# Score products of causal cross attention and self attention on 32 rows, two at a time; one bank for all projections

## The diff under test

A score in c0 and s1 now contracts over the 32 rows of its pair of heads. The products of two pairs are issued one after the other into two of four banks, and in c0 the two mask products after both. The keys keep two masked copies in place of eight. The projections, the transposes of x and the output projection share one bank in place of two; the projections are placed at other units, the queries and keys of the second half in the batch before. The loop takes one batch in each turn. In c1 the score is as before; the single bank, the placement and the loop hold for it too.

```diff
     TURNED = 2 * GROUP
     LAG = 1 if top else 2
-    AHEAD = 2 if top else 3
+    AHEAD = 2 if top else 4
...
         qT = core.sb(f"{tag}_qT", [P, KC, S])
-        kz = core.sb(f"{tag}_kz", [P, KC, 2 if top else NH // KC, S])
+        kz = core.sb(f"{tag}_kz", [P, KC, 2, S])
...
-        j_bank = [core.ps(f"{tag}_j{n}") for n in range(2)]
+        j_bank = core.ps(f"{tag}_j")
...
 
-        def s_bank(n, u):
-
-            return s_banks[(UNITS * n + u) % AHEAD]
+        assert UNITS % AHEAD == 0
+
+        def s_bank(u):
+
+            return s_banks[u % AHEAD]
 
...
 
-            body(0, 0, True, False)
-            assert (B - 2) % AHEAD == 0
-            with engine.Fori(STEP, last_base - AHEAD * STEP + 1, AHEAD * STEP) as i:
-                for n in range(AHEAD):
-                    body(i + n * STEP if n else i, (n + 1) % AHEAD, False, False)
-            body(last_base, (B - 1) % AHEAD, False, True)
+            body(0, True, False)
+            with engine.Fori(STEP, last_base - STEP + 1, STEP) as i:
+                body(i, False, False)
+            body(last_base, False, True)
...
                         for t in range(QT):
-                            last = nc.tensor.transpose(j_bank[1][:, k * S + t * P:k * S + (t + 1) * P],
+                            last = nc.tensor.transpose(j_bank[:, k * S + t * P:k * S + (t + 1) * P],
...
-                def project_q(j, m):
+                def project_qk(j, m):
 
                     if m == 0:
                         pe.wait_ge(xT_ready, j + STEP)
                         if cross:
                             pe.wait_ge(cT_loaded, j + STEP)
-                        wait_reuse(pe, norm.summed, j - STEP)
                     else:
                         pe.wait_ge(v_ready, j + HALF)
                     for k in range(KC):
-                        nc.tensor.matmul(j_bank[m][:, 0:S], w.wq[:, k * D + m * P:k * D + (m + 1) * P],
+                        nc.tensor.matmul(j_bank[:, 0:S], w.wq[:, k * D + m * P:k * D + (m + 1) * P],
                                          xT[:, k, :], start=k == 0, stop=k == KC - 1)
-
-                def project_k(j, m):
-
                     for k in range(KC):
-                        last = nc.tensor.matmul(j_bank[m][:, S:2 * S], w.wk[:, k * D + m * P:k * D + (m + 1) * P],
+                        last = nc.tensor.matmul(j_bank[:, S:2 * S], w.wk[:, k * D + m * P:k * D + (m + 1) * P],
                                                 cT[:, k, :], start=k == 0, stop=k == KC - 1)
...
-                def project_v(j, m, t):
-
-                    if m == 1 and t == 0:
-                        pe.wait_ge(q_ready, j + STEP)
-                        pe.wait_ge(k_ready, j + STEP)
...
-
-                def score(i, n, u):
+                def project_v(j, m):
+
+                    pe.wait_ge(q_ready, j + (m + 1) * HALF)
+                    pe.wait_ge(k_ready, j + (m + 1) * HALF)
+                    for t in range(QT):
+                        for k in range(KC):
...
+                    last.then_inc(v_ps, HALF)
+
+                def ready_to_score(i, u):
 
                     m, qt, j = unit(u)
-                    if u % HALF == 0:
-                        pe.wait_ge(q_ready, i + u + HALF)
-                    if qt == 0 and (not top or j == 0):
-                        pe.wait_ge(k_ready, i + u // HALF * HALF + (HALF if top else 2 * j + 2))
+                    if qt == 0 and j == 0:
+                        pe.wait_ge(q_ready, i + u // HALF * HALF + HALF)
+                        pe.wait_ge(k_ready, i + u // HALF * HALF + HALF)
                     wait_reuse(pe, s_read, i + u + 1 - AHEAD)
+
+                def products(u):
+
+                    m, qt, j = unit(u)
                     seen = keys(qt) * P
-                    out = fold(s_bank(n, u)[:, :], 2)[:, :, 0:seen]
-                    if top:
-                        rows = slice(32 * j, 32 * j + 32)
-                        moving = kz[rows, m, :, 0:seen]
-                    else:
-                        rows = slice(0, P)
-                        moving = kz[:, m, 2 * j:2 * j + 2, 0:seen]
-                    last = nc.tensor.matmul(out, qT[rows, m, qt * P:(qt + 1) * P], moving,
+                    rows = slice(32 * j, 32 * j + 32)
+                    return nc.tensor.matmul(fold(s_bank(u)[:, :], 2)[:, :, 0:seen],
+                                            qT[rows, m, qt * P:(qt + 1) * P], kz[rows, m, :, 0:seen],
                                             start=True, stop=not causal)
+
+                def mask(u):
+
+                    _, qt, _ = unit(u)
+                    out = fold(s_bank(u)[:, :], 2)[:, :, qt * P:(qt + 1) * P]
+                    return nc.tensor.matmul(out, g.ident16[:, :], g.causal16[:, :, :], start=False, stop=True)
+
+                def score(i, u):
+                    ready_to_score(i, u)
+                    products(u).then_inc(s_ps, 1)
+
+                def score_two(i, u):
+
+                    ready_to_score(i, u)
+                    ready_to_score(i, u + 1)
+                    first = products(u)
+                    second = products(u + 1)
                     if causal:
-
-                        last = nc.tensor.matmul(out[:, :, qt * P:(qt + 1) * P], g.ident16[:, :],
-                                                g.causal16[:, :, :], start=False, stop=True)
-                    last.then_inc(s_ps, 1)
+                        first = mask(u)
+                        second = mask(u + 1)
+                    first.then_inc(s_ps, 1)
+                    second.then_inc(s_ps, 1)
...
                         pe.wait_ge(ctx_ready, i + STEP)
+                        pe.wait_ge(v_ready, i + STEP if isinstance(i, int) and i == last_base else i + 2 * STEP)
                     for k in range(KC):
                         piece = ctxT[:, k, qt * P:(qt + 1) * P]
...
                 pe.wait_ge(val_zeroed, 1)
-                project_q(0, 0)
-                project_k(0, 0)
-                project_v(0, 0, 0)
-                project_v(0, 0, 1)
...
+                project_qk(0, 0)
+                project_v(0, 0)
+                project_qk(0, 1)
+                if top:
+                    for u in range(AHEAD):
+                        score(0, u)
+                else:
+                    for u in range(0, AHEAD, 2):
+                        score_two(0, u)
...
+                def body(i, first, last):
                     for u in range(UNITS):
                         if u + AHEAD < UNITS or not last:
-                            score(i, n, u + AHEAD)
+                            if top:
+                                score(i, u + AHEAD)
+                            elif u % 2 == 0:
+                                score_two(i, u + AHEAD)
                         behind(i, first, u)
-                        if u == 1:
-                            project_q(i, 1)
-                        if u == 2:
-                            project_k(i, 1)
-                        if u in (4, 5) and not first:
-                            tail(i - STEP, u - 4)
-                        if u in (7, 8):
-                            project_v(i, 1, u - 7)
+                        if u == 3:
+                            project_v(i, 1)
+                        if u in (5, 6) and not first:
+                            tail(i - STEP, u - 5)
+                        if u == 7 and not last:
+                            turn_x(i + STEP)
                         if u == 9 and not last:
-                            turn_x(i + STEP)
-                        if u == 10 and not last:
-                            project_q(i + STEP, 0)
+                            project_qk(i + STEP, 0)
                         if u == 11 and not last:
-                            project_k(i + STEP, 0)
-                        if u in (12, 13) and not last:
-                            project_v(i + STEP, 0, u - 12)
+                            project_v(i + STEP, 0)
+                        if u == 13 and not last:
+                            project_qk(i + STEP, 1)
...
                     last.then_inc(q_ready, HALF)
-                    if top:
-                        for h in range(2):
-                            last = nc.scalar.activation(kz[:, m, h, :], j_bank[m][:, S:2 * S], ACT.Identity,
+                    for h in range(2):
+                        if top:
+                            last = nc.scalar.activation(kz[:, m, h, :], j_bank[:, S:2 * S], ACT.Identity,
                                                         bias=bk[:, m, h:h + 1], scale=g.pair_mask[:, h:h + 1])
-                        last.then_inc(k_ready, HALF)
-
-                def key_rows(j, m, pair):
-
-                    if pair == 0:
-                        act.wait_ge(qk_ps, j + (m + 1) * HALF)
-                        wait_reuse(act, s_ps, j + (m - 1) * HALF)
-                    for h in (2 * pair, 2 * pair + 1):
```

(140 more changed lines are left out.)

## The program it belongs to

```python
# layer 0, cross attention (c0): causal
scores = einsum('bhqd,bhkd->bhqk', qh, kh) / sqrt(16)
scores = where(tril(ones), scores, -inf)
out = einsum('bhqk,bhkd->bhqd', softmax(scores), vh) @ Wo.T
# layer 1, self attention (s1)
scores = einsum('bnqd,bnkd->bnqk', q, k) / sqrt(256)
out = einsum('bnqk,bnkd->bnqd', softmax(scores), v)
# layer 1, cross attention (c1): the 32 largest scores of a row alone
top_scores, top_idx = top_k(scores, 32)
out = einsum('bhqk,bhqkd->bhqd', softmax(top_scores), v[top_idx]) @ Wo.T + bo
x = layernorm(x + out)        # after each
```

## Where the time went without the edit

| | us |
|---|---|
| time, median of 3 (2407.0 to 2408.85) | 2408.8 |
| span of the profiled execution | 2405.3 |
| PE busy | 1962.5 (82%) |
| DVE busy | 1547.6 (64%) |
| ACT busy | 999.3 (42%) |
| POOL busy | 920.3 (38%) |

### Its profile

The page is one execution under the profiler, slowest core; times in us unless marked ns, Lnnn a source line. Parts: engine busy times, 40 slices in busy tenths (PEclk is TensorE's granted clock), DMA queues, the critical chain, the costliest instruction groups (busy, mean ns, idle before and its releaser), DMA issues. The chain is left out here.

```text
span 2405.3 us, 41541 instructions
## 1 busy us (share of the span) xinstructions
PE 1962.5 (82%) x9684; PEld 1288.8 (54%) x9685; DVE 1547.6 (64%) x5012; ACT 999.3 (42%) x3189; POOL 920.3 (38%) x1140
## 2 busy tenths in 40 slices
PE   1988999759999739999588788887998865999990
PEld 1775666536767526666344444444444443767670
DVE  1454566444444356676599999999999954444445
ACT  0116666311111126767366666666666631111110
POOL 0333444212222125555355555545555530232321
PEclk7999999779999869999666666666656657999995
DMA  9000000210000154000000000000000021111103
GB/s 338 34 0 10 10 10 9 105 36 33 33 33 33 40 200 146 2 0 0 27 6 1 6 5 1 5 5 1 5 1 5 1 80 55 33 33 33 33 28 109
DMA packets 57896, 92.89 MB, mean 39 GB/s; under 512 B 5968, under 2 KB 47760, under 8 KB 57232
## 3 DMA queue, kind: packets, MB, share of 16 engines
q1 hardware_dynamic: 39072, 60.39, 7.2%
q0 software_dynamic: 7488, 20.46, 2.6%
q10 hardware_dynamic: 11184, 10.49, 1.4%
HBM read 74.81 MB, written 16.52 MB: 38 GB/s over the span
## 5 line engine op out<-in xcount | busy, mean ns | idle before, releaser
L747 PE MATMUL c_s<-c_kz,c_qT 32*128 32x512 f32 (+2 forms) x512 | 317.3, 710 | 20.0 <-ACT c_prob L908 18.0
L1518 ACT ACTIVATE e_hid<-e_raw 128x512 f32<-128x512 f32 x156 | 98.3, 630 | 529.9 <-DVE e_raw L1548 529.9
L1034 DVE MATCH_REPLACE8 c_rest<-c_top,c_rest 128x256 f32<-128x256 f32 x768 | 307.7, 407 | 1.1 <-issue 0.4
L664 POOL TENSOR_TENSOR c_prob<-c_prob,c_inverse 128x512 f32<-128x512 f32 (+1 forms) x256 | 238.3, 933 | 149.8 <-DVE c_inverse L1004 139.8
L763 PE MATMUL c_t<-ident,c_prob 128*128 128x128 f32 x896 | 185.3, 336 | 131.9 <-POOL c_prob L664 131.8
L763 PEld LDWEIGHTS c_t<-ident,c_prob 128*128 128x128 f32 x896 | 123.5, 168 | 313.6 <-POOL c_prob L664 257.0
L1468 PE MATMUL e_u<-w_up,e_xgT 128*128 x624 | 285.3, 601 | 1.9 <-DVE e_xgT L1528 1.4
L1030 DVE MAX8 c_top<-c_rest 128x8 f32<-128x256 f32 x768 | 285.2, 412 | 0.8 <-DVE c_top L1030 0.7
L1489 PE MATMUL e_yb<-w_down,e_hidT 128*128 x1248 | 282.5, 380 | 1.1 <-DVE e_hidT L1536 1.1
L780 PE MATMUL c_o<-c_probT,c_val 128*32 128x128 f32 x1792 | 247.2, 341 | 0.9 <-DVE c_probT L1012 0.8
L1489 PEld LDWEIGHTS e_yb<-w_down,e_hidT 128*128 128x128 f32 x1248 | 231.7, 191 | 30.2 <-issue 2.5
(11 more groups left out here) (252 smaller groups left out, 3682.0 us busy)
## 6 DMA issues: line engine op xcount, KB each, us to landing
w_up<-in_L_up SPq DMA_DIRECT2D x16, 1024.0 KB, 13.8
w_down<-in_L_down SPq DMA_DIRECT2D x16, 1024.0 KB, 12.2
r_bias_up<-in_L_b_up SPq DMA_DIRECT2D x2, 4096.0 KB, 18.8
k_rows<-ys ACTq DMA_DIRECT2D x32, 256.0 KB, 2.8
c_cT<-in_ctxT SPq DMA_DIRECT2D x16, 256.0 KB, 2.6
x_rows<-x_all SPq DMA_DIRECT2D x2, 2048.0 KB, 8.4
x_all<-in_x SPq DMA_DIRECT2D x1, 2048.0 KB, 8.9
e_bias_down<-in_L_b_down SPq DMA_DIRECT2D x2, 1024.0 KB, 4.7
```

The lines of the kernel that those rows point to most:

```text
L664: nc.gpsimd.tensor_tensor(slot[:, :, 0:n], slot[:, :, 0:n], spread(inverse[:, u % PROBS, :], n, 2), ALU.mult)\
L747: last = nc.tensor.matmul(out, qT[rows, m, qt * P:(qt + 1) * P], moving, start=True, stop=not causal)
L1034: last = nc.vector.match_replace(rest[:, u % 2, r % 2, h, :], top8[:, u % 2, h, r, :], src[h], NEG)
L1518: nc.scalar.activation(hid[:, c * 512:(c + 1) * 512], raw[:, c * 512:(c + 1) * 512], func)\
```

## Expected

It took TensorE, busy 28 to 29 of 30 us in c0 and s1, to set the pace. Of at most 122 us saved on scores it counted half, 61 us, giving 2348 us, between 2305 and 2390.

## Timing with the edit

Slower: a run takes 13.7% more time than it did.

The changed kernel takes 2737.18 us (2723.61 to 2756.5, 4 runs) against 2408.46 us: 1.137 times the time before, 95% interval 1.1323 to 1.1421, or 329 us more.

What follows compares the result with a forecast made beforehand.

Steps and rivals of the forecast that it cites:

- from a cheaper product to a shorter time: In c0 and s1, TensorE sets the pace, so cheaper score products shorten the kernel; 61 us counted.
- half of the products' saving: Score products of c0 and s1: of 122 us at most, 61 us counted as gained.
- the other half: The uncounted half of the 122 us, taken to hold row switches and TensorE's waiting for the single projection bank.
- switches of rows: TensorE changing between 32 and 128 rows; put within the uncounted half, with no size of its own.
- TensorE waiting in line while ScalarE empties the single projection bank: TensorE held up at the one projection bank; put within the uncounted half, with no size of its own.
- The saving on ScalarE's key copies: ScalarE loses three quarters of its masked key copies, about 16 us per 95 us of s1, off the path.
- The step on the products themselves: In c0 and s1, two products on different groups of 32 rows work side by side; a score could cost half.
- the prediction's upper bound: Scores at half cost would save 68 us in s1, 33 and 21 in c0: 122 us at most.
- a fall of the clock: A thinner TensorE load lets the clock fall as in c1, where it is 0.65; part of the strongest other side.
- the other side: Row groups do not overlap or the clock falls; handoffs add some 30 us, 2440 us; slower given 0.08.
- The row that the prediction gave for a thin load: The profile row of c1 with clock 0.65, cited for a thinner TensorE load letting the clock fall.
- there the change only moves projections, and I expect nothing: In c1, which is VectorE's at 29.8 of 30 us, no effect on time was expected.

## Afterwards

### Why the prediction was wrong

Forecast were 2348 us, 61 us less than before; measured were 2737 us, 329 us more.

The main cause of the measured outcome is the place of the pair of score products in TensorE's line. Some terms first: a unit u is two heads and one of two tiles of queries, a pair is the products of two units, and the exponentials of the units go through four buffers, the slots. At unit u the pair of u+4 and u+5 waits for ScalarE's exponentials of unit u+1, where a single product had waited for those of u, and it stands ahead of TensorE's transposes of u-2. Those transposes free the slot for the exponentials of u+2, and VectorE must copy them out before it takes the maxima of u+3; the next pair waits for the exponentials of u+3. So TensorE, ScalarE and VectorE took turns: two units took 6.9 us of the self attention where they had taken 4.1, and TensorE idled 112 us of 439 there for the exponentials ahead of its score products, where it had idled 11 of 264. With nothing changed but the transposes, and the weighted sums that follow them, issued ahead of the pair, the kernel took 2526 us, 211 us less. With one product at a time in the place of the pair it took 2551 us. Twice the slots alone did nothing (2739 us), as VectorE's order held back the exponentials of u+3 all the same; with its maxima taken a unit earlier too it took 2607 us.

The step of the prediction that failed is the one from a cheaper product to a shorter time. It took TensorE's busy time as what sets the pace of the two stages, counted half of the products' saving (61 us), and put all waiting within the other half, naming the switches of rows and "TensorE waiting in line while ScalarE empties the single projection bank". The wait of the products for the exponentials, 4.3 us in its rows of the self attention, got no price for the new order; the runs showed it at 112 us in that stage. The prediction never followed which unit a product waits for: four banks looked like more room than three, but handed out in pairs, ahead of the transposes, they gave less. The saving on ScalarE's key copies was called off the path, but ScalarE's exponentials are what the pair came to wait for. (The 95 us of self attention in the same sentence are some 107, from 1050 us to the last transposes at 1157; no term of the sum uses them.)

The step on the products themselves was right in kind. Two products on different groups of 32 rows do run side by side: 1.06 us for two, against 1.72 for two of 128 rows at full clock, so 0.33 us saved for a unit where the prediction's upper bound had 0.53. The Trainium skill, "TensorEngine Tiling (Array Packing)", section Tiling Modes, says that tiles of the array can work in parallel; this trace agrees, with 1.06 us against 1.72. But a product on 32 rows with no second one beside it took 1.05 us, longer than one on 128 rows (0.86 to 0.96), so the gain comes from the second product alone. The switches of rows, which the prediction named and did not size, may be what that costs; no run separates them.

The prediction named a fall of the clock as the way to the other side. The clock fell, to 0.69 over the self attention, from a stage before with TensorE busy 95% at 1.00 to one busy 73% (1.00 is 2.4 GHz, 0.5 is 1.2). It followed the waits: with the transposes ahead of the pair it came back to 0.92. The rows had a share in it: with the circle in place and products of 128 rows the kernel took 2715 us at clock 0.96, so that in this order the 32 rows, meant to save, cost 23 us. The row that the prediction gave for a thin load, of the top-k attention at clock 0.65, shows TensorE busy 27.3 us of 30, so it does not show what it was cited for. The size given for the other side, 2440 us, was far too small, as it took the waits for 2 us in a batch.

Of the top-k attention the prediction said "there the change only moves projections, and I expect nothing"; that was wrong too, it lost 49 us. The output projection had been moved one unit later and the residual sum on VectorE, the full engine of that stage, had not. With the sum one unit later as well, on top of the transposes ahead of the pair, the stage went from 824 to 781 us and the kernel to 2445 us.

That leaves 38 us over the kernel before (2445 against 2407 in the same round), in spite of the cheaper products. Of the 41 us between the two profiled executions about 26 lie inside the three attentions (10 in the causal one, 4 in the self attention, 12 in the top-k one). The other 15 lie just ahead of them, where the queries and keys of the second half are now projected before the first scores: at the start of the top-k attention 20.8 us pass from the transposes of x to the first scores (1188.88 to 1209.64), where it was 13.5 (1166.71 to 1180.18). Within the self attention two waits are still longer than before: TensorE idles 41 us for the exponentials (11 before), since the transposes of u-1 still stand behind the pair and free the slot of u+3, and ScalarE idles 33.6 us ahead of its query copies (13.3 before), which may be the single bank's, where a projection must be emptied before the following one may start. How the rest divides between these, and whether the loop of one batch in each turn has a share, was read from the waits or not looked into at all; no run tried it.

### What to carry to other kernels

Before issuing two products where one was issued, write down for each engine's fixed order which unit each waits for, and look for a circle: what the pair waits for must not need anything that stands behind the pair, by any engine's line. More buffers do not help where the order of another engine closes the circle too. Here a product on 32 rows paid only with a second one beside it. And when a producer moves by one step, move its reader in the other engine's line too, above all where that reader sits on the full engine.

### What the runs showed of the hardware that was not expected

A second product on another group of 32 rows, right behind the first, added 0.01 us: two took 1.06 us and one alone 1.05, where one on 128 rows took 0.86 to 0.96 and two 1.79, all between transposes of 128 rows at full clock.

With nearly the same busy share, TensorE was granted 0.69 in the self attention with products of 32 rows (busy 322 of 439 us) and 0.96 with products of 128 rows (271 of 393 us). The rows alone do not decide it: with 32 rows and the shorter circle it was granted 0.92 and 0.98. What in the work decides this was not isolated.
